# Half of the attention mask moved from TensorE matmuls to a VectorE AND, and the row minima taken one unit further ahead

## The diff under test

In the masked stage the mask matmuls stay for the first half of each unit only. For the second half the exponentials are taken unmasked, and VectorE clears the excluded ones with a bitwise AND over 128x1024 words, in place, against a table `kept` (all ones or zero) made once; `pv` waits for that AND. The AND of a unit is listed one unit later, in its first half, behind that half's `pv` and its ring D fills. In both narrow stages LEAD goes from five units to six, and `QB` is listed one unit earlier.

```diff
-LEAD, LAG = 5, 2
+LEAD, LAG = 6, 2
@@ narrow_extras
-    rest += [(4 * s - 1, ("QB", b, s)) for s in range(NHG)]
+    rest += [(4 * s - 2, ("QB", b, s)) for s in range(NHG)]
@@ narrow_schedule
-        for p, gap in enumerate((values + within, behind)):
+        keep = [("keep", (u - 1) // per, (u - 1) // T % NHG, (u - 1) % T)] if 0 < u <= total else []
+        for p, gap in enumerate((values + within + keep, behind)):
@@ narrow_attention_stage: tables, TensorE
+            kept = sb("kept", [P, T, S], I32)
-                    if masked and kind == "open":
+                    opens = masked and p == 0
+                    if opens and kind == "open":
                         for e in range(2):
                             mm(out[:, e, :], g.ident_b[:, :], mbT[:, kc, :], start=True, stop=False)
-                            mm(out[:, e, :], KQA[rows, s, 0, keys], KQA[rows, s, 1, :], start=not masked, stop=False)
+                            mm(out[:, e, :], KQA[rows, s, 0, keys], KQA[rows, s, 1, :], start=not opens, stop=False)
@@ pv
-                    A.wait_emptied(pe, ("st", b, s, kc, 1))
+                    if masked:
+                        pe.wait_ge(s_kept, unit(b, s, kc) + 1)
+                    else:
+                        A.wait_emptied(pe, ("st", b, s, kc, 1))
@@ VectorE
+                dve.wait_ge(s_mk, T + 1)
+                ch.link(nc.vector.tensor_scalar(kept[:, :, :], mbT[:, :, :], 0.0, -1.0, ALU.is_equal, ALU.mult))
...
+                elif kind == "keep" and masked:
+                    s, kc = step[2:]
+                    A.wait_emptied(dve, ("st", b, s, kc, 1))
+                    pair = PT[:, (2 * unit(b, s, kc) + 1) % NPT, :, :].bitcast(I32)
+                    nc.vector.tensor_tensor(pair, pair, kept[:, kc, :].unsqueeze(1).to_broadcast([P, 2, S]),
+                                            ALU.bitwise_and).then_inc(s_kept, 1)
```

More of the change, by code:

```diff
@@ L1108, in narrow_attention_stage @@
         s_xn, s_f, s_hl = sem("xn"), sem("full"), sem("hi_lo")
-        s_pv, s_os, s_ob = sem("pv"), sem("osum"), sem("out_bias")
+        s_pv, s_os, s_ob, s_kept = sem("pv"), sem("osum"), sem("out_bias"), sem("kept")
         s_vch, s_pch = sem("vchain"), sem("pchain")
```

## The program it belongs to

```python
scores = jnp.einsum('bhqd,bhkd->bhqk', query, key_) / jnp.sqrt(jnp.float32(DK))
scores = jnp.where(mask == 0, jnp.float32(-1000000000.0), scores)   # third attention only
attn = jax.nn.softmax(scores, axis=-1)
x = jnp.einsum('bhqk,bhkd->bhqd', attn, value)
```

## Where the time went without the edit

| | us |
|---|---|
| time, median of 3 runs (6649.66 to 6663.91) | 6655.12 |
| profiled execution: its time, and its span | 6644.02, 6642.2 |
| PE busy, DVE busy, ACT busy over the span | 5486.9, 4473.1, 2579.5 |
| third attention, 4152 to 4875: PE, DVE, ACT busy of 723.0 | 673.65, 406.32, 355.83 |
| fourth attention, 5568 to 6146: PE, DVE, ACT busy of 578.0 | 522.94, 379.65, 351.09 |

### One profiled run, no edit

How to read it: one execution, slowest core, us unless ns; L and a number is a source line. 1 busy time by engine, 2 the same in 40 slices (tenths; PEclk the granted TensorE clock), 3 DMA queues, 4 the chain that set the end, 5 groups by cost and what they waited for, 6 DMA issues and landing times. The chain is left out here.

```text
span 6642.2 us, 84157 instructions
## 1 busy us (share of the span) xinstructions
PE 5486.9 (83%) x25486; PEld 3219.3 (48%) x25616; DVE 4473.1 (67%) x9816; ACT 2579.5 (39%) x3807; POOL 1374.6 (21%) x995
## 2 busy tenths in 40 slices
PE   5888888887878888687858886999969997999787
PEld 2333333333333433465636664333348884333676
DVE  6666677666466666777767776555556776666787
ACT  2444334444355555211112221444444444656222
POOL 2334333333023333122212222111100001110000
PEclk9999999999989999888979997999989998999899
DMA  1000000000000000000030000000010000000000
GB/s 51 4 3 3 3 3 0 3 3 4 0 23 6 3 6 3 13 1 1 1 114 0 0 0 25 7 7 7 1 44 0 0 0 18 10 7 1 24 0 25
DMA packets 75505, 71.34 MB, mean 11 GB/s; under 512 B 12178, under 2 KB 70611, under 8 KB 75027
## 3 DMA queue, kind: packets, MB, share of 16 engines
q1 hardware_dynamic: 75284, 68.83, 3.4%
HBM read 64.62 MB, written 4.19 MB: 10 GB/s over the span
## 5 line engine op out<-in xcount | busy, mean ns | idle before, releaser
L543 POOL TENSOR_TENSOR l0x_SU<-l0x_SU,l0x_PT 128x512 f32<-128x512 f32 x384 | 512.5, 1355 | 414.8 <-ACT l0x_PT L769 412.6
L1443 DVE CUSTOM_DVE_ANT_0 l2x_masked_scores<-l2x_d,l2x_mbn 128x512 bf16<-128x512 f32 x512 | 329.7, 688 | 158.9 <-PE l2x_d L1261 156.8
L919 DVE TENSOR_REDUCE l0x_mpart<-l0x_d 128x1 f32<-128x512 f32 x528 | 341.7, 685 | 121.0 <-PE l0x_d L609 70.3
L769 ACT ACTIVATE l0x_PT<-l0x_a 128x512 f32<-128x512 f32 x512 | 292.4, 597 | 309.0 <-PE l0x_a L634 278.2
L1345 ACT ACTIVATE l2x_PT<-l2x_a 128x1024 f32<-128x1024 f32 x256 | 262.3, 1025 | 363.3 <-PE l2x_a L1277 362.7
L1446 DVE TENSOR_REDUCE l3x_negm<-l3x_d 128x1 bf16<-128x512 f32 x512 | 325.4, 687 | 86.9 <-PE l3x_d L1261 80.4
L1345 ACT ACTIVATE l3x_PT<-l3x_a 128x1024 f32<-128x1024 f32 x256 | 261.9, 1025 | 220.1 <-PE l3x_a L1277 219.1
L632 PE MATMUL l0x_a<-l0x_QA,l0x_KHI 128*128 128x512 f32 x512 | 255.4, 499 | 63.2 <-ACT l0x_PT L769 63.2
L2694 PE MATMUL l1c_d<-l1f_XS,l1c_CT 128*128 128x256 f32 x1024 | 257.2, 402 | 58.8 <-DVEq L2201 39.3
L648 PE MATMUL l0x_o<-l0x_PT,l0x_V 128*64 128x512 f32 x1024 | 293.1, 658 | 9.4 <-ACT l0x_OS L774 9.4
L2340 ACT ACTIVATE l1a_LC<-l1a_LC 128x512 f32<-128x512 f32 x134 | 84.6, 631 | 549.4 <-DVEq L2283 549.4
(11 more groups left out here) (521 smaller groups left out, 14774.1 us busy)
## 6 DMA issues: line engine op xcount, KB each, us to landing
l1b_EW<-in_L_expert_w SPq DMA_DIRECT2D x16, 1024.0 KB, 8.8
l0x_CN<-in_ctx SPq DMA_DIRECT2D x9, 512.0 KB, 3.9
l1x_CN<-in_ctx SPq DMA_DIRECT2D x9, 512.0 KB, 3.9
X<-in_x SPq DMA_DIRECT2D x1, 4096.0 KB, 15.1
l2x_CN<-in_ctx SPq DMA_DIRECT2D x8, 512.0 KB
l3x_CN<-in_ctx SPq DMA_DIRECT2D x8, 512.0 KB
out<-X SPq DMA_DIRECT2D x1, 4096.0 KB, 13.5
l2f_HF<-in_L_W SPq DMA_DIRECT2D x6, 512.0 KB, 5.1
```

Source lines behind the costliest of these rows:

```text
L543: nc.gpsimd.tensor_tensor(total, so_far, PT[:, i % NPT, :], ALU.add).then_inc(s_su, 1)
L769: nc.scalar.activation(PT[:, i % NPT, :], A.bank(b, step)[:, :], ACT.Exp).then_inc(A.emptied, 1)
L919: ins = nc.vector.tensor_reduce(mpart[:, k:k + 1], out[:, :], AX.X, ALU.max)
L1443: nc.vector.tensor_tensor_reduce(masked_scores[:, Dv.at[step] % 3, :], bank, mbn[:, qc, :], -1.0, 3e38, ALU.add, ALU.min, least).then_inc( ...
```

## Timing with the edit

The kernel needs nearly the same time, 0.45% more.

The changed kernel takes 6688.66 us, median of 16 runs (6663.02 to 6696.66), against 6656.78 for the kernel before, median of 16: a ratio of 1.0045, 95% interval 1.0037 to 1.0053. It is 32 us slower, where 58 us less were forecast.

The account below looks back on a forecast made before the run. TensorE was taken to bound the third attention, busy 674 of 723 us. Masks -69, QB waits -25 and -20, stands +45, layer norm +8 and table +3 gave -58 us, so 6597 us, range 6550 to 6645.

Parts of the forecast that it names:

- mask matmuls gone: Third attention: one pair of mask matmuls fewer per unit, 0.54 us of TensorE each, 128 units, saves 69 us.
- QB earlier and longer lead: Scores no longer wait for a just-evicted QB: 25 us saved in the third attention, 20 in the fourth.
- stands behind the AND, layer norm included: Third attention: TensorE waits 0.8 us for a maxima bank in some 7 of 16 units, +45 us; layer norm +8.
- table, and start of the stage: The table for the AND was forecast to add 3 us.
- The step that failed: Third attention: each 128x1024 AND on VectorE takes 1.22 us, so 128 of them add 156 us to VectorE.
- The other side: Nearly every unit stands 1.0 us, VectorE's queue never draining: +128 us, half the QB waits back, about 6695; slower 0.06.

## Afterwards

### Why the prediction was wrong

The main cause of the slower time is the place of the AND in VectorE's list, behind the eviction of a projection tile. It costs 101 us in the third attention (760.5 us there, 659.2 with the AND ahead of the tile), more than masks and lead bring. In two parts: the AND's own 1.22 us lies between TensorE and a bank that it needs, so that TensorE stands idle (a stand, below), and the same eviction starts GpSimd's rotary addition (of the cosine and sine parts of the projection), beside which the AND takes 2.34 us. The forecast had the first part and missed the second.

By terms, each from the stretch between first and last exponential of a stage in two kernels that differ in that term. Four kernels beside the one before were run: the changed one, one with the longer lead and the earlier QB but no AND, and the changed one with GpSimd's addition held back until the AND is done, or with the AND listed ahead of the projection tile:

| term | forecast | measured |
|---|---|---|
| mask matmuls gone, AND where it costs no stand (lead alone 705.8, AND ahead of the tiles 659.2) | -69 | -46.6 |
| QB earlier and longer lead (third 722.9 to 705.8, fourth 577.7 to 563.4) | -45 | -31.4 |
| stands behind the AND, layer norm included (659.2, to 721.5 with the addition held back) | +53 | +62.3 |
| GpSimd's addition against the AND, and the clock (721.5 to 760.5) | 0 | +39.0 |
| table, and start of the stage (77.4 to 82.3; 79.9 with the lead alone) | +3 | +4.9 |
| sum | -58 | +28 |

The medians differ by 32 us; the sum is taken from one profiled execution of each kernel. The collision, 39 us, is the largest of the misses, which add up to 86. Without it the forecast would still have been some 50 us too low, at the upper end of the range of 6550 to 6645: that kernel took 6648.38 us, because the masks and the QB waits brought 36 us less than forecast and the stands cost 9 more.

- **The step that failed** is that each AND takes 1.22 us, the duration of another two-operand pass in another stage, so that the collision with GpSimd stood in the sum at nothing. In 20 of 128 it took 2.34 us. Whether a rotary addition would start just then was never asked, though the kernel's list has the AND right behind the eviction that releases the addition. With the addition held back until the AND was done, and nothing else altered, the kernel took 6648.38 us instead of 6688.66.
- **The clock** carries over half of these 39 us. Read in windows of 1 us, the time that the granted clock takes from the stage, each window weighed by what it lacks of full speed, is 31.4 us in the changed kernel and 8.9 with the addition held back; it was nothing before. (2.4 of the 31.4 lie in the first 5 us of the stage, ahead of the long stands.) The stands themselves fell from 67.2 to 50.8 us. 22.5 and 16.4 make up the 39. This split rests on the trace and was not run by itself. A stand of TensorE thus cost more than its own length: around the end of each of the 14 stands of 2.25 us the granted clock fell to the lower level, 1.2 GHz, for some us, and in one of these stretches a product with values took 1.94 us for 1.07.
- **The stand behind the AND was forecast well**: VectorE evicts the projection tile, does the AND and only then reads the maxima tile that TensorE waits for. The forecast was 0.8 us in 7 of 16 units, which is 45 us; with the addition held back there were 54 stands of 0.94 us in 128 units, 50.8 us. Of the 62.3 us, 47 are these stands (3.5 us are left with the AND ahead of the tile) and 8.5 the clock; the rest is not assigned. That the layer norm adds to it was not shown.
- **The masks brought 46.6, not 69 us.** 0.54 us per pair was read in one place. The kernel with the AND ahead of the tile against the one with the lead alone, from the first half's scores to the second half's, unit by unit: 0.48 us less in the 38 units that have only the product with values between, 0.39 in 17 that have a transpose of the outputs besides, 0.36 on the mean of the 70 that have a projection. In all units that is 51 us; some 4.5 us come back in the other halves, 3.6 of them in six halves that transpose the next context. Part of what a projection keeps can be read: the mask matmul started 1.79 us behind the start of the projection (mean of 56), and without masks the first matmul of the scores or maxima starts 1.88 us behind it, so 0.09 of the 0.54 us stays there. The stands that are left, 3.5 us, are in these numbers too. The rest was not followed up.
- **The QB waits brought 31, not 45 us.** They vanish in the kernel with the lead alone, but QB's tile takes its turn in ring A, the PSUM banks of the scores, and the next half waits longer for the exponential ahead of it: 17.5 us in the third attention, before 12.9, and 20.2 in the fourth, before 10.3. These 14.5 us are about what is missing.
- **The other side** was named with a near time, 6695 us, but with another mechanism, a queue of VectorE that never drains and a stand of 1.0 us in nearly every one of the 128 units. There were 61 stands, and VectorE was fuller in the fastest kernel (544 of 660 us) than in the slow one (561 of 761). That the time came near is luck.

### What to carry to other kernels

Where an in-order engine gets new work, its place in the list weighs more than its load: put it where the engine idles for a producer, here ahead of the tile that it waits for (6589 us), not behind that tile (6689 us), though VectorE has idle time in either case. Before pricing a two-operand pass over SBUF by its duration elsewhere, look at what the instruction ahead of it releases on GpSimd. And count a new stand of TensorE together with the clock after it.

### What the runs showed of the hardware

The AND of 128x1024 words, two operands in SBUF, took 1.22 us alone and 2.34 us when GpSimd's addition of 128x512, also two operands in SBUF, had started 0.01 us ahead; the addition kept its 1.27 us. So the AND lost 1.12 us, nearly the addition's whole length: it waited rather than shared. ANDs that began later within an addition or subtraction of GpSimd lost less, as these lines show (first the changed kernel, then the one with the AND ahead of the projection tile):

```profile
4618.98 1.27 POOL L1175 TENSOR_TENSOR l2x_F<-l2x_F 128x512 f32<-128x512 f32 x1 [25.45 <-DVEq L1444]
4619.34 1.99 DVE L1470 TENSOR_TENSOR l2x_PT<-l2x_PT,l2x_kept 128x1024 int32<-128x1024 int32 x1 [0.50 <-DVE l2x_F L1441]
...
4226.11 1.27 POOL L1175 TENSOR_TENSOR l2x_F<-l2x_F 128x512 f32<-128x512 f32 x1
4226.81 1.65 DVE L1470 TENSOR_TENSOR l2x_PT<-l2x_PT,l2x_kept 128x1024 int32<-128x1024 int32 x1
4227.44 1.49 POOL L1182 CAST l2x_HI<-l2x_F 128x512 fp32r<-128x512 f32 x1
```

With 0.91 us of the addition still to go the AND lost 0.77 us, with 0.57 it lost 0.43, and with 1.26 it lost 1.12: each time what was left of the addition, less 0.14 us. The other way round it is the same: the cast in the last line began with 1.02 us of the AND to go and took 1.49 us, 0.88 above its usual 0.61. In the changed kernel GpSimd's cast of 128x512 went from 611 to 1060 ns on the mean; each of the 21 long ones of 28 began while an AND ran:

```profile
L1175 POOL TENSOR_TENSOR l2x_F<-l2x_F 128x512 f32<-128x512 f32 x28 | 35.6, 1271 | 475.0 <-DVEq L1444 475.0
L1182 POOL CAST l2x_HI<-l2x_F 128x512 fp32r<-128x512 f32 x28 | 29.7, 1060 | 121.5 <-PE l2x_a L1247 120.6
```

The Trainium skill, "SBUF — State Buffer", section "Who interferes with whom", says that a VectorE instruction with two SBUF inputs contends with a GpSimd instruction that reads SBUF, that the ports which the two engines share are locked by one of them at a time, and that the order of issue decides which of the two blocks. The trace agrees: the addition, 0.01 us ahead, lost nothing, and the AND lost 1.12 us.
